# Shared FFN of an AdaLN block: two token buffers, and down products that start with the chunks at hand

**Profiler page.** The page is one execution under the profiler, slowest core; times in us unless marked ns, Lnnn a source line. Parts: engine busy times, 40 slices in busy tenths (PEclk is TensorE's granted clock), DMA queues, the critical chain, the costliest instruction groups (busy, mean ns, idle before and its releaser), DMA issues.

```text
span 989.4 us, 12087 instructions
## 1 busy us (share of the span) xinstructions
PE 905.7 (92%) x4416; PEld 666.7 (67%) x4416; DVE 513.7 (52%) x829; ACT 203.6 (21%) x349; POOL 326.3 (33%) x285
## 2 busy tenths in 40 slices
PE   3678999999999999677899999989999989999976
PEld 1256788888888887566676676667577666666664
DVE  3758888888878877527542232212233122134355
ACT  2211222222222222123111221201222111122100
POOL 0224767777776755410000211111220130121100
PEclk8789999999999999679999999989999999999999
DMA  8800311121221111548326886867688794784473
GB/s 305 284 1 17 101 65 65 64 74 64 87 93 64 53 65 54 189 151 314 113 43 221 292 251 207 282 214 266 216 281 287 229 318 187 240 278 151 131 287 143
DMA packets 65131, 166.81 MB, mean 169 GB/s; under 512 B 12353, under 2 KB 12993, under 8 KB 64449
## 3 DMA queue, kind: packets, MB, share of 16 engines
q1 hardware_dynamic: 51328, 121.94, 34.9%
q10 hardware_dynamic: 8640, 31.46, 8.6%
q0 software_dynamic: 5120, 12.85, 5.9%
HBM read 140.25 MB, written 25.97 MB: 168 GB/s over the span
## 4 chain that ended last, share of the span: by engine, by line
PE 48%; DVE 3%; issue 2%; ACT 1%; DMA 1%; DVEq 0%; ACTq 0%
PE psum L99 34%; PE psum L1511 8%; PE psum L1531 4%; PE psum L1497 1%; DVE rows L1249 1%; DMA rows<-in_ws 1%; ACT area L1159 1%; PE psum L1519 0%; DVE area L1254 0%; DVE acc L1274 0%; DVE acc L1266 0%; DVE acc L1280 0%; ACT L1152 0%; DVE wx_dn L1330 0%; PE psum L1486 0%
## 5 line engine op out<-in xcount | busy, mean ns | idle before, releaser
L99 PE MATMUL psum<-area 128*128 128x512 f32 x1584 | 389.6, 402 | 29.9 <-DVE area L1254 14.4
L99 PEld LDWEIGHTS psum<-area 128*128 128x128 f32 x1584 | 299.2, 192 | 112.7 <-issue 46.9
L99 PE MATMUL psum<-area,hT 128*128 128x512 f32 x768 | 198.7, 408 | 3.0 <-DVE hT L687 1.8
L99 PEld LDWEIGHTS psum<-area,hT 128*128 128x128 f32 x768 | 142.5, 192 | 38.0 <-issue 2.4
L1126 POOL DMA_INDIRECT x_scratch<-ye,row_of_slot x32 | 45.7, 1429 | 324.4 <-DVE ye L1296 232.3
L1249 DVE TENSOR_TENSOR rows<-sil,psum 128x512 f32<-128x512 f32 x44 | 30.2, 687 | 147.9 <-PE psum L99 142.1
L1511 PE MATMUL psum<-wx_gu,xs 128*64 128x352 f32 x512 | 79.3, 462 | 0.0
L396 POOL TENSOR_TENSOR scratch<-scratch,sin_t 128x512 f32<-128x512 f32 x32 | 52.8, 1649 | 54.5 <-DVE scratch L613 43.0
L1511 PEld LDWEIGHTS psum<-wx_gu,xs 128*64 128x64 f32 x512 | 35.3, 137 | 39.7 <-issue 39.7
L1266 DVE SCALAR_TENSOR_TENSOR acc<-psum,sig,acc 128x512 f32<-128x512 f32 x48 | 36.0, 750 | 50.0 <-PE psum L99 50.0
L1152 ACT ACTIVATE sil<-psum 128x512 f32<-128x512 f32 x44 | 26.3, 598 | 162.8 <-PE psum L99 162.8
(11 more groups left out here) (147 smaller groups left out, 1083.6 us busy)
## 6 DMA issues: line engine op xcount, KB each, us to landing
area<-h2T_scratch ACTq DMA_DIRECT2D x12, 2048.0 KB, 8.8
wx_gu<-in_wg_x SPq DMA_DIRECT2D x32, 704.0 KB, 6.6
wx_gu<-in_wu_x SPq DMA_DIRECT2D x32, 704.0 KB, 8.8
wx_dn<-in_wd_x SPq DMA_DIRECT2D x32, 512.0 KB, 6.3
h2T_scratch<-h2T SPq DMA_DIRECT2D x16, 512.0 KB, 2.9
scratch<-in_wmod SPq DMA_DIRECT2D x6, 1024.0 KB, 5.9
wx_dn<-in_wd_x SPq DMA_DIRECT2D x32, 192.0 KB, 7.5
rows<-in_x SPq DMA_DIRECT2D x16, 256.0 KB, 3.3
```

Of the source, the lines that this page charges most:

```text
L99: last = nc.tensor.matmul(out, l, r, start=n == 0, stop=n == len(passes) - 1)
```

**Starting point.**

| what | before |
|---|---|
| time, median of three runs | 990.79 us |
| the profiled execution: its time, its span | 991.33 us, 989.4 us |
| TensorE matmul busy | 905.7 us (92%) |
| VectorE, ScalarE, GpSimd busy | 513.7, 203.6, 326.3 us |
| matmuls of line 99 that read `area` alone | 1584, 389.6 us busy |
| idle of TensorE ahead of them | 29.9 us |
| stretch 426 to 531 us (units 0 to 2): TensorE busy | 88.1 of 105 us |
| stretch 531 to 930 us (units 3 to 13): TensorE busy | 390.3 of 399 us |
| stretch 930 to 989.4 us (units 14 and 15): TensorE busy | 44.2 of 59.4 us |

**Task.**

```python
mod = (silu(c) @ wmod).reshape(2, 6, 1, -1)          # sa, ca, ga, sb, cb, gb
x = x + ga * attention(layernorm(x) * (1 + ca) + sa)
h = layernorm(x) * (1 + cb) + sb
...
probs = softmax(h @ Wr); topw, topi = top_k(probs, 4)
shared = silu(h @ Wsg) * (h @ Wsu) @ Wsd             # [2048,512] x [512,1408] twice, then x [1408,512]
shared = shared * sigmoid(h @ Wse)
...                                                  # gather 64 slots per expert, 32 experts of 352, scatter-add
out = x + gb * (shared + routed)
```

**Change tried.** The token rows get a second buffer, a new tensor of 16 KB a partition in SBUF, and a semaphore for each buffer; the read of the next block of rows is issued at the start of a unit. The first two of the four down products of a unit are begun with the chunks ahead of the last one, and each is closed with the last chunk's three matmuls; the order of PSUM banks for the down products depends on the number of chunks in the group, so that the first two do not write banks that the last chunk still uses. The waits on the evacuation of these banks are set to match. Number and sizes of matmuls and transfers are the same.

```diff
@@ -92,11 +92,11 @@
     begin_ffn(2)
 
 
-def product(nc, out, pairs):
+def product(nc, out, pairs, start=True, stop=True):
 
     passes = [(l[u], r[w]) for l, r in pairs for u, w in ((0, 0), (0, 1), (1, 0))]
     for n, (l, r) in enumerate(passes):
-        last = nc.tensor.matmul(out, l, r, start=n == 0, stop=n == len(passes) - 1)
+        last = nc.tensor.matmul(out, l, r, start=start and n == 0, stop=stop and n == len(passes) - 1)
     return last
 
 
@@ -111,7 +111,7 @@
         cols = 2 * 3 * D
         cut = lambda i, n: area[:, i:i + n]
         self.ws = [cut(c * cols, cols).rearrange("p (s n) -> p s n", s=2) for c in range(GROUP)]
-        self.hT = cut(GROUP * cols, SUB * 2 * D).rearrange("p (i s c t) -> p i s c t", i=SUB, s=2, c=KC)
+        self.hT = [self.token_view(cut(GROUP * cols, SUB * 2 * D)), None]
         used = GROUP * cols + SUB * 2 * D
         self.guT = [cut(used + c * 2 * D, 2 * D).rearrange("p (s t) -> p s t", s=2) for c in range(GROUP)]
         self.ws_raw, self.gu = rows[:, 0:3 * D], rows[:, 3 * D:4 * D]
@@ -122,7 +122,12 @@
 
         self.wgu_in, self.wgu_hi, self.wgu_lo = sem("wgu_in"), sem("wgu_hi"), sem("wgu_lo")
         self.wdn_in, self.wdn_hi, self.wdn_lo = sem("wdn_in"), sem("wdn_hi"), sem("wdn_lo")
-        self.hT_in, self.gate_mm, self.up_mm = sem("hT_in"), sem("gate_mm"), sem("up_mm")
+        self.hT_in = [sem(f"hT_in{i}") for i in range(2)]
+        self.gate_mm, self.up_mm = sem("gate_mm"), sem("up_mm")
+
+    @staticmethod
+    def token_view(ap):
+        return ap.rearrange("p (i s c t) -> p i s c t", i=SUB, s=2, c=KC)
 
     def load_gu(self, sp, n):
         if n:
@@ -134,9 +139,9 @@
             sp.wait_ge(self.wdn_lo, n)
         sp.dma_start(self.ws_raw[:, self.down_w], self.weights[n][:, self.down_w]).then_inc(self.wdn_in, 16)
 
-    def load_tokens(self, sp, s):
-        sp.dma_start(raw(self.hT.rearrange("p i s c t -> p i (s c t)")), self.h2T[:, bass.ds(s * SUB, SUB), :])\
-          .then_inc(self.hT_in, 16)
+    def load_tokens(self, eng, s, n=0):
+        eng.dma_start(raw(self.hT[n % 2].rearrange("p i s c t -> p i (s c t)")), self.h2T[:, s * SUB:(s + 1) * SUB, :])\
+           .then_inc(self.hT_in[n % 2], 16)
 
     def gu_high(self, act, n, c):
         act.wait_ge(self.wgu_in, 16 * (n + 1))
@@ -156,11 +161,12 @@
         self.nc.vector.tensor_tensor(self.ws[c][:, 1, self.down_w], self.ws_raw[:, self.down_w],
                                      raw(self.ws[c][:, 0, self.down_w]), ALU.subtract).then_inc(self.wdn_lo, 1)
 
-    def multiply(self, which, r):
-
+    def multiply(self, which, r, n=0):
+
+        hT = self.hT[n % 2]
         w = lambda c: slice(which * D + c * P, which * D + (c + 1) * P)
         product(self.nc, self.pair[r][which],
-                [((self.ws[r][:, 0, w(c)], self.ws[r][:, 1, w(c)]), (self.hT[:, :, 0, c, :], self.hT[:, :, 1, c, :]))
+                [((self.ws[r][:, 0, w(c)], self.ws[r][:, 1, w(c)]), (hT[:, :, 0, c, :], hT[:, :, 1, c, :]))
                  for c in range(KC)]).then_inc(self.gate_mm if which == 0 else self.up_mm, 1)
 
 
@@ -842,7 +848,7 @@
                 def begin_ffn(part):
                     if part == 1:
                         pe.wait_ge(shared.wgu_lo, 1)
-                        pe.wait_ge(shared.hT_in, 16)
+                        pe.wait_ge(shared.hT_in[0], 16)
                         pe.wait_ge(q_out, NT)
                         shared.multiply(0, 0)
                         pe.wait_ge(g_out, NT)
@@ -946,6 +952,7 @@
         logits, ident = io["logits"], io["ident"]
         shared, psum = io["shared"], io["psum"]
         ws, pair, down_w = shared.ws, shared.pair, shared.down_w
+        shared.hT[1] = shared.token_view(sb("tokens1", [P, SUB * 2 * D], F32R))
         hT_in, gate_mm, up_mm, wgu_lo, wdn_lo = shared.hT_in, shared.gate_mm, shared.up_mm, shared.wgu_lo, shared.wdn_lo
         gu, guT = shared.gu, shared.guT
         acc = sb("acc", [P, NT, D])
@@ -1005,7 +1012,13 @@
         pos_i, c1, c0 = (by_tile(x[:, 0:PE_].bitcast(I32)) for x in (rows[1], ye, gb_rows))
 
         psG, psU, psT, psY = (psum[:, i] for i in (2, 3, 6, 7))
-        down_bank = [shared.bankB[0], shared.bankB[1], shared.bankA[0], shared.bankA[1]]
+        bankA, bankB = shared.bankA, shared.bankB
+
+        def down_bank(u, r):
+
+            first, second = (bankB, bankA) if chunks_of(u) == GROUP else (bankA, bankB)
+            return (first if r < 2 else second)[r % 2]
+
         x2m = wx_gu[:].rearrange("p b r n -> p (b r n)")[:, 0:NT * D].rearrange("p (t d) -> p t d", d=D)
 
         table_in, gb_in = sem("table_in"), sem("gb_in")
@@ -1181,11 +1194,16 @@
                         act.wait_ge(xd_mm, p)
                     nc.scalar.copy(xguT[:], psT[:, 0:FX * P].rearrange("p (c m) -> p c m", c=FX)).then_inc(mid_done, 1)
 
-                def load_tokens(u):
-
-                    act.wait_ge(up_mm, chunk_no(u + 1, 0))
-                    shared.load_tokens(act, tokens_of(u + 1))
-
+                def load_next_tokens(u):
+
+                    n = token_loads(u)
+                    later = [v for v in range(u, ALL_UNITS) if token_loads(v) == n + 1]
+                    if later and (u == 0 or token_loads(u - 1) < n):
+                        if u:
+                            act.wait_ge(up_mm, chunk_no(u, 0))
+                        shared.load_tokens(act, tokens_of(later[0]), n)
+
+                load_next_tokens(0)
                 gate(0, 0)
                 up(0, 0)
                 shared.gu_high(act, 2, 2)
@@ -1195,13 +1213,12 @@
                 shared.down_high(act, 1, 1)
 
                 for u in range(ALL_UNITS):
-                    last = chunks_of(u) - 1
+                    if u:
+                        load_next_tokens(u)
                     for what, r in pe_order(u):
                         if what == "gate":
                             gate(u, r)
                         elif what == "up":
-                            if r == last and u + 1 < ALL_UNITS and tokens_of(u + 1) != tokens_of(u):
-                                load_tokens(u)
                             up(u, r)
                             if (u, r) == (0, 1):
                                 shared.down_high(act, 2, 2)
@@ -1259,11 +1276,11 @@
                         dve.wait_ge(r_sig, 1)
                     dve.wait_ge(dn_mm, SUB * u + r + 1)
                     if u < UNITS:
-                        v.tensor_scalar(acc[:, i], down_bank[r][:], sig[:, i:i + 1], None, ALU.mult).then_inc(dn_evac, 1)
+                        v.tensor_scalar(acc[:, i], down_bank(u, r)[:], sig[:, i:i + 1], None, ALU.mult).then_inc(dn_evac, 1)
                     else:
                         if r == 0:
                             dve.wait_ge(dn_evac, SUB * u)
-                        v.scalar_tensor_tensor(acc[:, i], down_bank[r][:], sig[:, i:i + 1], acc[:, i], ALU.mult, ALU.add)\
+                        v.scalar_tensor_tensor(acc[:, i], down_bank(u, r)[:], sig[:, i:i + 1], acc[:, i], ALU.mult, ALU.add)\
                             .then_inc(dn_evac, 1)
 
                 def times_gb(u, r):
@@ -1452,20 +1469,32 @@
                     if which == 0:
                         pe.wait_ge(wgu_lo, GROUP * (u // UNITS) + c + 1)
                         if c == 0:
-                            pe.wait_ge(hT_in, 16 * token_loads(u))
+                            n = token_loads(u) - 1
+                            pe.wait_ge(hT_in[n % 2], 16 * (n // 2 + 1))
                     if c == 0 and u:
-                        pe.wait_ge(dn_evac, SUB * u - 1 + which)
+                        pe.wait_ge(dn_evac, SUB * u - 1 + which if chunks_of(u - 1) == GROUP else SUB * u - 3 + which)
+                    if c == 1 and u:
+                        pe.wait_ge(dn_evac, SUB * u)
                     if c == 2:
                         pe.wait_ge(gu_done, q - 1)
-                    shared.multiply(which, c)
+                    shared.multiply(which, c, token_loads(u) - 1)
 
                 def down(u, r):
                     n = chunks_of(u)
+
+                    def part(k, chunks):
+                        return product(nc, down_bank(u, k)[:], [(halves(guT[c], slice(k * P, (k + 1) * P)),
+                                                                 halves(ws[c][:], down_w)) for c in chunks],
+                                       start=chunks[0] == 0, stop=chunks[-1] == n - 1)
+
                     if r == 0:
+                        pe.wait_ge(wdn_lo, GROUP * (u // UNITS) + n - 1)
+                        pe.wait_ge(gu_lo, chunk_no(u, n - 1))
+                        part(0, range(n - 1))
+                        part(1, range(n - 1))
                         pe.wait_ge(wdn_lo, GROUP * (u // UNITS) + n)
                         pe.wait_ge(gu_lo, chunk_no(u, n))
-                    product(nc, down_bank[r], [(halves(guT[c], slice(r * P, (r + 1) * P)), halves(ws[c][:], down_w))
```

(2 more changed lines are left out.)

**Predicted.** TensorE was taken to bound the stage, running without pause except at a few waits. Waits removed gave 22 us, faster matmuls 3.8 less 1 for new waits: 25 us, so 990.8 - 25 = 966 us, range 960 to 973.

**After the run.** Run time went down by 2.6%.

The changed kernel took 964.98 us (964.48 to 965.38, four runs) against 990.62 us (990.02 to 991.01, four runs) before: 25.6 us less, a ratio of 0.9743 with a 95% interval of 0.9731 to 0.9756. The profiled execution has a span of 962.7 us; before it was 989.4.

A forecast was written before the change was run, and what follows sets the result against it.

The forecast's parts named there:

- the three waits put down to "issue": Start of units 6, 10 and 15: reads of 2 MB of token rows; with two buffers all 10.5 us go.
- the early down part: Ahead of the down products: 7 us of 9.9 saved in three waits, 2.8 us together in units 14 and 15.
- this competition: Unit 0: the earlier token read competes with the weights and VectorE is busy routing, so 7 of 9.9 us were counted.
- the late split of down weights in unit 4: One TensorE wait for a late split of down weights, 1.7 us, expected to go too.
- matmuls slowed after a wait: Matmuls ran slowly after some waits, as in unit 6; 3.8 us expected back, less 1 us for new small waits.
- The strongest case against: Token reads delay unit 0's split weights and mixed units' expert weights beyond the waits removed: near 995 us; slower, chance 0.02.

**Why the prediction was right.**

A unit is a group of three chunks of the shared expert's columns (two in the last group, units 12 to 15) with a block of 512 token rows; there are 16, units 0 to 15. The forecast was 966 us, from a sum of 25 us, and 964.98 us was measured, 25.6 us less than before.

A unit computes the gate and up products of its chunks, splits each chunk's result in a high and a low half on ScalarE and VectorE, and closes with four down products; the change begins two of these four with the chunks that are already split.

The main cause of the 25.6 us is that TensorE, which sets the pace from 440 us on, no longer stands still at two kinds of place: for the read of the next 512 token rows, and for the split of the last chunk ahead of the down products. With that the matmuls that ran slowly behind these waits became faster too. The shared products in the four profiled executions:

| kernel | span | idle of TensorE ahead of them | their busy time |
|---|---|---|---|
| before | 989.4 us | 29.9 us | 389.6 us |
| two token buffers and early reads alone | 977.4 | 21.0 | 388.2 |
| early down products alone | 985.4 | 25.1 | 389.3 |
| the whole change | 962.7 | 9.8 | 384.6 |

The halves are worth more together than apart. With two token buffers alone, the reads a unit earlier, the kernel took 979.94 us, 11 us less by the ratio and 12 by the medians. With the early down products alone it took 990.16 us, some 2 us less, and not clearly apart from the kernel before (ratio 0.9982, interval 0.9963 to 1.0002). The two gains make 13 to 14, the whole change 25.6. The rest is mostly what the early down products win and a single token buffer takes back: with them alone the waits ahead of the down products and for the down weights fell by 12.3 us and the waits for token rows grew by 8.9, from 10.5 to 19.4 us, and the matmuls stayed as slow as before. Once the reads are early, the same down products are worth 14.7 us of the span.

Point by point:

- That the three waits put down to "issue" at the start of units 6, 10 and 15 were the late token reads, and would all go: right. They were 10.5 us and are 0. With two buffers but the reads issued late they were 10.6 us and the time was 990.71, so the moment of issue is the cause and the buffer only permits it.
- That the early down part would put up to 2.8 us of work into a wait in a unit of three chunks and 1.4 in one of two, and so save about 7 us in units 0 to 2 and 2.8 in units 14 and 15: over-sized, by 2.1 us. The five waits fell from 14.4 to 6.7 us, 7.7 and not 9.8. Units 1 and 2 saved 2.7 and 2.25 us. Most of what is missing is in unit 0, where 4.44 us became 0.85 + 3.17, a gain of 0.4. The token read, now issued at 439.97 us, shares the DMA engines with the experts' weights and the 256 KB of down weights for chunk 2, which took 6.0 us to land instead of 2.7 (the median of two such reads before); ScalarE stood 3.51 us for them, and the last chunk's split came behind. The prediction named this competition and sized it too small. With that read moved behind the weights, the weights landed in 2.6 us and the wait was 1.22. The rest is in unit 15: the wait is 1.35 us, not 0.85. In the trace VectorE is busy with four of the final additions until 948.35 us and multiplies the last chunk only then; no run tests this. The Trainium skill, page "DMA: Bandwidth & Descriptors", section "Issuing engines are not separate DMA queues", says that transfers started by different engines run on the same 16 DMA engines and interleave. The trace agrees: the read was on ScalarE's queue, the weights on SyncE's, and the weights took 3.3 us longer to land.
- That the late split of down weights in unit 4, 1.7 us, would be covered: right, that wait is 0.
- That matmuls slowed after a wait would give back 3.8 us, less 1 us for new waits: under-sized. The 24 matmuls of unit 6 took 2.7 us less, the 36 of the down products of unit 2 took 10.03 us before at a granted clock of 0.83 and would take 8.5 at the full one, 1.5 less, and the 48 of unit 15 about 1.2 less. In unit 0, which still waits, they took 0.3 more (10.03 us before, 3.00 + 7.30 after). That is 5.1 us, near the 5.0 by which the busy time in the table fell, and the new waits within units are already in the 6.7 us. So this point gave 2.3 us more than its 2.8, and the saving ahead of the down products 2.1 less: that the sum came within 1 us of the measured gain is in part luck.

In sum: 7.7 + 1.7 + 10.5 + 5.1 = 25.0 us of the 25.9 that the traces show from the shared stage's first matmuls to the end of the span (26.7 less 0.85 that the attention stage was shorter in that execution). The other 0.9 us is not located.

The strongest case against, reads that delay the weights by more than they save, was real in unit 0 only. In the mixed units 3 to 13 the changed kernel has TensorE busy in 394.0 of 394 us from 526 to 920 us, so no expert weight came late enough to stop TensorE there.

**What to carry to other kernels.**

Two waits between the issue of a transfer and its first use are not two gains to be added: when the first of them or the work between gets shorter, the wait at the use can grow by about as much, as it did here, so move the issue first and shorten the work second. In this kernel a second buffer was worth what it did to the moment of issue: 11 to 12 us with the reads a unit earlier, none that could be measured with the issue where it was. When a large read is moved to a quieter-looking place, look for the small transfer that starts beside it and that an engine is standing for.

**What the runs showed of the hardware.**

How slow the matmuls behind a wait are does not follow from the length of the wait alone. The view of stretches (busy time of TensorE, its weight load, VectorE, ScalarE, GpSimd; granted clock; DMA share; GB/s) in the kernel before:

```profile
655.60:663.80 8.20, 8.20 (x25) 6.25 (x25) 0.00 (x0) 0.60 (x1) 0.35 (x1) 0.67 0.26 74
813.00:818.60 5.60, 5.57 (x24) 4.42 (x24) 0.00 (x0) 0.60 (x1) 1.00 (x2) 1.00 0.62 175
...
976.50:982.30 5.80, 5.73 (x24) 4.43 (x24) 3.82 (x6) 0.00 (x0) 0.00 (x0) 1.00 0.19 72
```

and in the kernel with two buffers alone, for the last 24 matmuls:

```profile
963.70:971.00 7.30, 7.29 (x24) 5.58 (x24) 4.70 (x7) 0.00 (x0) 0.00 (x0) 0.77 0.26 102
```

After a wait of 4.15 us the clock was 0.67 over the next 8.2 us; after 2.79 us it was 1.00. The last 24 matmuls stood behind a wait of 2.25 us in both kernels, and ran at 1.00 in one and 0.77 in the other, 1.6 us apart. The waits of 4.05 us in the kernel with the early down products alone gave 0.63 and 0.77, and a wait of 2.55 us, with two buffers and the reads issued late, 0.77 (24 matmuls in 7.31 us).

Cut finer, the stretches hold two levels, 0.50 and 1.00 of the full clock. Behind the wait of 4.15 us the clock was 0.50 from 655.6 to 661 us and 1.00 from 662 us on. Behind the wait of 2.25 us, with two buffers alone, the matmuls began at a mean of 0.92 (963.7 to 965 us), ran at 0.50 from 965 to 968 us, and at 0.97 in the mean from there to 971: most of the slow part came when TensorE was already at work again. The Trainium skill, page "TensorE: Matmul & The Clock Gate", section "Part 1: The HAM clock gate (the "warmup" mystery)", gives this gate two states, 1.2 and 2.4 GHz. The traces agree, and 0.67 and 0.77 are means over stretches that hold both: 24 matmuls in 7.33 us are neither the 5.7 of the full clock nor its double.

The DMA engines were nearly full while the first of the early token reads ran beside the weights: in the changed kernel the stretch from 440 to 453 us moved 370 GB/s at a busy share of 0.96. That 2 MB read took 14.6 us to land, against the median of 10.4 for reads into that buffer.
